# Pairwise attention over groups of 48: gates in quarter-wide rows beside the scores, masks built late, a 376-wide last step

**Trace summary.** How to read it: one execution, slowest core, us unless ns; L and a number is a source line. 1 busy time by engine, 2 the same in 40 slices (tenths; PEclk the granted TensorE clock), 3 DMA queues, 4 the chain that set the end, 5 groups by cost and what they waited for, 6 DMA issues and landing times.

```text
span 868.7 us, 20305 instructions
## 1 busy us (share of the span) xinstructions
PE 732.3 (84%) x7438; PEld 288.2 (33%) x7438; DVE 839.5 (97%) x298; ACT 728.6 (84%) x2544; POOL 787.9 (91%) x462
## 2 busy tenths in 40 slices
PE   4888888888888888888898888888988888888886
PEld 1333333333333333333333333333333333333332
DVE  6999999999999999999999999999999999999997
ACT  4887789788889777898888797788898777978887
POOL 7999989899999899899999998999999898989992
PEclk9999999999999999999999999999999999999999
DMA  3112211111212111111121112122112121211431
GB/s 43 35 37 38 36 32 37 38 30 38 41 28 41 38 30 36 32 37 37 33 41 36 32 38 37 30 36 40 30 37 42 30 36 34 36 36 30 120 108 50
DMA packets 14493, 34.70 MB, mean 40 GB/s; under 512 B 6140, under 2 KB 6336, under 8 KB 14480
## 3 DMA queue, kind: packets, MB, share of 16 engines
q0 software_dynamic: 9216, 25.37, 16.5%
q1 hardware_dynamic: 5264, 9.18, 3.4%
HBM read 29.99 MB, written 4.48 MB: 40 GB/s over the span
## 4 chain that ended last, share of the span: by engine, by line
DVE 49%; issue 24%; PE 14%; ACT 11%; DVEq 1%; DMA 1%; ACTq 0%; POOL 0%
DVE pairs L361 49%; PE score L433 8%; ACT pairs L506 6%; PE score L426 4%; ACT hidden L540 2%; PE members L409 2%; ACT ringed L495 1%; ACT all_gates L526 0%; DMA gathered<-in_table_dram,soon_idx 0%; DVEq L158 0%; ACT ringed L496 0%; DVEq L355 0%; DMA raw_soon<-in_r_group_dram 0%; ACT firsts_table L490 0%; DVE last_sums L372 0%
## 5 line engine op out<-in xcount | busy, mean ns | idle before, releaser
L361 DVE TENSOR_TENSOR pairs<-members,ringed 128x3312 f32<-128x3312 f32 (+2 forms) x256 | 826.9, 3304 | 17.6 <-ACT ringed L496 17.4
L433 PE MATMUL score<-pairs,weights 128*32 128x376 f32 x6144 | 553.2, 507 | 49.6 <-ACT gates L522 45.1
L270 POOL TENSOR_TENSOR pairs<-ringed 128x2208 f32<-128x2208 f32 (+1 forms) x128 | 528.1, 4126 | 23.3 <-ACT ringed L496 21.3
L506 ACT ACTIVATE pairs<-ringed 128x47 f32<-128x47 f32 (+1 forms) x2048 | 472.6, 327 | 0.0
L433 PEld LDWEIGHTS score<-pairs,weights 128*32 128x32 f32 x6144 | 189.7, 114 | 329.4 <-issue 299.1
L252 POOL DMA_INDIRECT gathered<-in_table_dram,person_idx x186 | 180.5, 971 | 38.4 <-issue 32.8
L409 PE MATMUL members<-ident,gathered 128*128 128x128 f32 (+1 forms) x512 | 128.4, 303 | 75.3 <-DVE pairs L361 72.3
L540 ACT ACTIVATE hidden<-score,bias 128x1128 f32<-128x1128 f32 x127 | 152.6, 1202 | 18.8 <-PE score L433 17.9
L409 PEld LDWEIGHTS members<-ident,gathered 128*128 128x128 f32 (+1 forms) x512 | 70.7, 138 | 197.6 <-issue 146.9
L522 ACT ACTIVATE gates<-score,bias 128x1128 f32<-128x1128 f32 x31 | 37.2, 1201 | 106.9 <-PE score L426 106.9
L274 POOL TENSOR_TENSOR pairs<-ringed 128x184 f32<-128x184 f32 x128 | 76.5, 598 | 0.0
(11 more groups left out here) (63 smaller groups left out, 23.2 us busy)
## 6 DMA issues: line engine op xcount, KB each, us to landing
gathered<-in_table_dram,person_idx POOLq DMA_INDIRECT x186, 3.5
sum_rows<-hidden SPq DMA_DIRECT2D x124, 17.6 KB
gate_rows<-gates SPq DMA_DIRECT2D x31, 70.5 KB, 2.0
all_gates<-gate_rows SPq DMA_DIRECT2D x1, 1692.0 KB, 7.7
all_sums<-sum_rows SPq DMA_DIRECT2D x1, 1692.0 KB, 13.2
all_gates<-gate_rows SPq DMA_DIRECT2D x1, 493.5 KB, 4.3
all_sums<-sum_rows SPq DMA_DIRECT2D x1, 493.5 KB, 5.3
raw_rows<-in_r_group_dram SPq DMA_DIRECT2D x1, 96.0 KB, 2.4
```

Source lines behind the costliest of these rows:

```text
L270: nc.gpsimd.tensor_tensor(rows_of(q % 2, k0, ROWS + 1 - k0), repeated(ringed[:, q, :, HEADS:G], ROWS + 1 - k0), ring_from(q, k0, ROWS + 1 ...
L361: nc.vector.tensor_tensor(rows_of(q % 2, k0, nk), repeated(here[:, :, HEADS:G], nk), ring_from(q, k0, nk), ALU.mult).then_inc(done, 1)
L433: last = nc.tensor.matmul(score[CT * t:CT * (t + 1), q % 2, s, 0:SEG], weights[:, c, :], pairs[:, q % 2, c, t, s * SEG:(s + 1) * SEG], sta ...
L506: last = nc.scalar.activation(pairs[:, q % 2, c, t, col:col + G - 1 - a], ringed[:, q, u, a + 1:G], ACT.Copy, scale=ringed[:, q, u, a:a + 1])
```

**Timings so far.**

| what | value |
|---|---|
| median of 3 runs | 870.02 us (867.8 to 870.47) |
| profiled execution, its own time | 870.39 us |
| its span in the trace | 868.7 us |
| VectorE (DVE) busy | 839.5 us, 97% |
| GpSimd (POOL) busy | 787.9 us, 91% |
| TensorE (PE) busy | 732.3 us, 84% |
| ScalarE (ACT) busy | 728.6 us, 84% |

**Task.**

```python
B, G, D, HID = (512, 48, 256, 30)
first = jnp.sum(first_embed[group][..., 0], axis=1)
v = person_embed[group]
iu, ju = np.triu_indices(G, k=1)
e = v[:, iu, :] * v[:, ju, :]
h = jax.nn.sigmoid(jnp.einsum('bpd,dh->bph', e, W1) + b1)
a = jax.nn.sigmoid(jnp.einsum('bph,ho->bpo', h, W2) + b2)[..., 0]
a_hat = jax.nn.softmax(a, axis=1)
second = jnp.einsum('bpd,bp,d->b', e, a_hat, p)
return jax.nn.sigmoid(first + second) * 2.0 - 1.0
```

**Change tried.** Three things change together. First, gates: a step's gates are made in two halves of two quads, each pair segment cut into quarters of 94 columns, so that a quad's 1128 gates fill 12 rows x 94 columns. They are written to columns 376 to 469 of the even score set, which no score uses, ahead of the transposes in the program of an even quad, and ScalarE reads them right behind that quad's `hidden`. One half is stored by six transfers. Second, GpSimd builds its masks behind the last product instead of ahead of the first. Third, in the last step gates and sums lie in 96 partitions x 376 columns, the last quad's segments are taken in the order 0, 2, 1, VectorE takes 15 rows of each quad, the early fetch and two of the exponents move some steps ahead, and the quotient of the last groups is made after a matmul has brought their sums to the other groups' partitions. `XH` is 0, so the new head scores are an empty loop, and the row counts of the pairs stay as they were.

```diff
-    ROWS_DVE_LAST = (16, 16, 16, 16)
+    ROWS_DVE_LAST = (15, 15, 15, 15)
...
+    PQ = 2
+    GATE_ROWS = max(SEGS, STEP_QUADS)
+    QUARTER = SEG // QB
+    TAIL = SEGS * CT
+    EARLY_STEP = STEPS - 5
+    LAST_ORDER = (0, 2, 1)
...
-        gate_w = sb("gate_w", [P, CT])
+        w2_col = sb("w2_col", [P, 1])
+        gate_w = sb("gate_w", [P, GATE_ROWS, CT])
-        gates = sb("gates", [P, PAIRS])
+        gates = sb("gates", [P, 2, PQ, QUARTER])
+        gates_of = score[:, 0, 0:PQ, SEG:SEG + QUARTER]
+        last_gates_of = members[0:TAIL, 0, P:P + SEG]
...
+        def half_before(n, q):
+            if q == 0 and not is_first(n):
+                return n - 1, 1
+            if q == PQ and not is_last(n):
+                return n, 0
+            return None
...
+                def store_gates(n, h):
+                    for qq in range(PQ):
+                        quad_rows = gate_rows[bass.ds(STEP_B * n + QB * (PQ * h + qq), QB), :]
+                        for s in range(SEGS):
+                            part = quad_rows[:, s * SEG:(s + 1) * SEG].rearrange("t (j w) -> j t w", w=QUARTER)
+                            sp.dma_start(part, gates[s:P:GATE_STRIDE, h, qq, :]).then_inc(s_gateout[h], 16)
...
-                    if not is_last(n):
-                        sp.wait_ge(s_gates_read, n + 1)
-                        sp.dma_start(gate_rows[bass.ds(STEP_B * n, STEP_B), :],
-                                     gates[0:P:GATE_STRIDE, :]).then_inc(s_gateout, 16)
+                        if half_before(n, q):
+                            store_gates(*half_before(n, q))
...
-                nc.vector.tensor_scalar(gate_w[:, :], gate_w[:, :], 0.25, None, ALU.mult)
+                for t in range(QB):
...
+                    nc.vector.tensor_scalar(own, one, 0.25, None, ALU.mult)
...
-                def make_gates(n, s):
-                    for q in range(STEP_QUADS):
-                        last = nc.tensor.matmul(score[CT * q:CT * (q + 1), gate_set(n), s, 0:SEG], gate_w[:, :],
-                                                hidden[:, q, s * SEG:(s + 1) * SEG], start=True, stop=True)
-                    return last
+                def make_gates(h):
+                    for qq in range(PQ):
+                        for s in range(SEGS):
+                            for j in range(QB):
+                                at = s * SEG + j * QUARTER
+                                nc.tensor.matmul(gates_of[CT * j:CT * (j + 1), qq, :], gate_w[:, s, :],
+                                                 hidden[:, PQ * h + qq, at:at + QUARTER],
+                                                 start=(s == 0), stop=(s == SEGS - 1))
+                def make_last_gates(q, s):
+                    return nc.tensor.matmul(last_gates_of[CT * s:CT * (s + 1), :], gate_w[:, q, :],
+                                            hidden[:, q, s * SEG:(s + 1) * SEG], start=(q == 0), stop=(q == STEP_QUADS - 1))
...
                 def step(n):
                     for q in range(STEP_QUADS):
-                        if q == 1:
-                            if not is_first(n):
-                                pe.wait_ge(s_gates_read, n)
-                        elif not (is_first(n) and q == 0):
+                        if not (is_first(n) and q < 2):
                             pe.wait_ge(s_read, quads_to(n, q - 2))
                         pe.wait_ge(s_first_seg, quads_to(n, q))
-                        scored = [make_scores(q, 0)]
+                        first = make_scores(q, 0)
...
+                        if half_before(n, q):
+                            pe.wait_ge(s_read, quads_to(n, q - 1))
+                            make_gates(half_before(n, q)[1])
                         pe.wait_ge(s_edve, quads_to(n, q))
                         if not beyond(n, q + 2):
                             transpose_quad((q + 2) % STEP_QUADS, n + 1 if q < 2 else n + 2)
                         pe.wait_ge(s_epool, quads_to(n, q))
-                        scored.append(make_scores(q, 1))
+                        make_scores(q, 1)
                         pe.wait_ge(s_eact, quads_to(n, q))
...
-                        if q == 0 and not is_first(n):
-                            pe.wait_ge(s_read, quads_to(n, -1))
-                            for s in range(SEGS):
-                                last = make_gates(n - 1, s)
-                            last.then_inc(s_gates, 1)
+                        make_scores(q, 2).then_inc(s_score, 1)
                 pe.wait_ge(s_masks, 1)
...
+                def read_gates(n, h):
+                    if not is_first(n):
+                        act.wait_ge(s_gateout[h], 16 * PQ * SEGS * n)
+                    return nc.scalar.activation(gates[:, h, :, :], gates_of, ACT.Tanh, bias=bias2[:, :])
...
-                        if q == 0 and not is_first(n):
-                            read_gates(n - 1)
...
+                        last = nc.scalar.activation(hidden[:, q, :].rearrange("p (s w) -> p s w", s=SEGS),
+                                                    score[:, q % 2, :, 0:SEG], ACT.Tanh, bias=bias1[:, :])
+                        if half_before(n, q):
+                            last = read_gates(*half_before(n, q))
+                        last.then_inc(s_read, 1)
```

More of the change, by code:

```diff
@@ L30, in group_scores_program @@
     PAIRS = G * (G - 1) // 2
+    XH = 0
     HEADS = 2
-    RN = G - HEADS
-    ROWS = RN // 2 - 1
-    HALF = RN // 2
+    LEAD = XH + HEADS
+    RN = G - LEAD
+    ROWS = (RN - 1) // 2
+    HALF = RN // 2 if RN % 2 == 0 else 0
     HALF_AT = ROWS * RN
     HEADS_AT = HALF_AT + HALF
+    X_AT = HEADS_AT + sum(G - 1 - XH - a for a in range(HEADS))
     RING = G + ROWS
@@ L61, in group_scores_program @@
     assert D == CH * P and PAIRS == SEGS * SEG and SEG <= 512 and GT * P == OB * G and 2 * QB * G == 3 * P and 1 + HID <= CT
-    assert STEPS * STEP_B == B and TILE_ROWS == STEPS * 2 * GT and HEADS_AT + 2 * G - 3 == PAIRS
+    assert STEPS * STEP_B == B and TILE_ROWS == STEPS * 2 * GT and X_AT + sum(G - 1 - a for a in range(XH)) == PAIRS
+    assert GATE_ROWS <= GATE_STRIDE and STEP_QUADS == 2 * PQ and 2 * SEG <= X_AT and SEG + QUARTER <= 512
     assert ROWS_FIRST < min(ROWS_DVE + ROWS_DVE_LAST) and max(ROWS_DVE + ROWS_DVE_LAST) < ROWS
@@ L131, in group_scores_program @@
         s_read = sem("s_read")
-        s_gates = sem("s_gates")
-        s_gates_read = sem("s_gates_read")
         s_sumout = [sem(f"s_sumout{q}") for q in range(STEP_QUADS)]
-        s_gateout = sem("s_gateout")
+        s_gateout = [sem(f"s_gateout{h}") for h in range(2)]
         s_last_score = sem("s_last_score")
@@ L204, in fetch_early @@
                 def fetch_early(steps_done, done, pieces):
-                    sp.wait_ge(s_gateout, 16 * steps_done)
+                    for s in s_gateout:
+                        sp.wait_ge(s, 16 * PQ * SEGS * steps_done)
                     for s in s_sumout:
@@ L228, in step @@
                                          hidden[0:P:CT, q, :]).then_inc(s_sumout[q], 16)
-                    if not is_last(n):
-                        sp.wait_ge(s_gates_read, n + 1)
-                        sp.dma_start(gate_rows[bass.ds(STEP_B * n, STEP_B), :],
-                                     gates[0:P:GATE_STRIDE, :]).then_inc(s_gateout, 16)
-                with sp.Fori(0, STEPS - 2) as n:
+                        if half_before(n, q):
+                            store_gates(*half_before(n, q))
+                step(0)
+                with sp.Fori(1, EARLY_STEP) as n:
                     step(n)
@@ L238, in _ @@
                              for dst, rows in ((all_gates, gate_rows), (all_sums, sum_rows))])
-                step(STEPS - 2)
+                with sp.Fori(EARLY_STEP, STEPS - 1) as n:
+                    step(n)
                 step(STEPS - 1)
@@ L284, in _ @@
                     gather_odd(o)
-                nc.gpsimd.memset(spread[:, :], 0.0)
+                for n in range(STEPS):
+                    for q in range(STEP_QUADS):
+                        multiply(n, q)
+                        o = 2 * n + (q + 1) // 2 + 1
+                        if n == 0 and q == 1:
+                            pool.wait_ge(s_idx, 1)
+                        if 2 <= o < 2 * STEPS:
+                            (gather_even if q % 2 else gather_odd)(o)
                 nc.gpsimd.memset(group_of[:, :, :], 1.0)
-                nc.gpsimd.memset(oct_of[:, :], 1.0).then_inc(s_ident0, 1)
+                nc.gpsimd.memset(oct_of[:, :], 1.0)
+                nc.gpsimd.memset(spread[:, :], 0.0).then_inc(s_ident0, 1)
                 pool.wait_ge(s_ident0, 2)
-                nc.gpsimd.affine_select(out=spread[:, :], in_=spread[:, :], compare_op=ALU.not_equal, fill=1.0,
-                                        base=GATE_STRIDE * LATE, pattern=[[-GATE_STRIDE, P]], channel_multiplier=1)
                 groups8 = group_of[:, :, :].rearrange("p j (o g) -> p j o g", g=OB)
@@ L300, in _ @@
```

(93 more changed lines are left out.)

103 lines of the change are left out of this document (55 added, 48 removed).

**Estimate beforehand.** VectorE's pair products were taken to bound the loop. From 870.0 us, 13 for loop waits and 1 at the end were subtracted and 0.3 added at the start, giving 856.3 us; predicted 856, range 850 to 871.

**Outcome.** Faster: a run takes 1.8% less time than it did.

The changed kernel takes 853.08 us (median of 4 runs, 852.87 to 854.17) against 869.34 us for the kernel before in the same comparison: ratio 0.9819, 95% interval 0.9804 to 0.9835, so faster by 1.8%.

What follows compares the result with a forecast made beforehand.

Steps and rivals of the forecast that it cites:

- VectorE's 15 waits of 1.16 us are what there is to gain: Ahead of a step's fourth quad: VectorE's waits on the `ringed` copy total 17.4 us, of which about 13 would go.
- The waits come from TensorE's idle 1.46 us for the read of the gates, and from ScalarE's 1.20 us: After a step's first quad: gates, their read and TensorE's idling delay the copy; 1.46 us goes, ScalarE regains about 0.9.
- Each half of the gates costs TensorE an estimated 2 us: Ahead of the third quad's and next step's first transposes: each half's matmuls take 2 us, with 1 to 2 to spare.
- The rival: gates ahead of the transposes make VectorE wait twice a step, 889 us: Loop: VectorE waits 1.2 us in each of 31 steps, 37 us in place of 17.4; chance of slower 0.15.
- The end gains 1 us: Kernel's end: narrower last sum and exponent save about 0.9 us each, 3.1 us of masks stand in the way; 1 gained.
- The start loses 0.3 us: Kernel's start: four small gate-weight operations on VectorE cost 0.3 us.

**Why the prediction was right, and where its reasons were not.**

The main cause of the 1.8% is that the gates of a whole step no longer stand in one block of 2.08 us in TensorE's program between the first and the second quad's scores, so that VectorE's fourth quad has a margin again. VectorE needs two things there: the copy from ScalarE, and the end of the second quad's scores on TensorE, which frees the buffer of pairs. In the kernel before they came at most 0.50 and 0.63 us ahead of need. In 15 steps TensorE's granted clock fell to half (1.2 of 2.4 GHz) during the first quad's scores, which then took 1.7 us longer, and in just these steps VectorE waited 1.16 us. In the changed kernel the two come 1.6 to 3.2 and 2.39 us ahead. Of its 15 stretches at half clock none began on a first quad's scores, but all lay on the way to one of these two releases, on a second or a fourth quad's scores, and 0.70 us or more was left each time.

The block alone was tried with the rest of the old kernel untouched: with two thirds of the gate matmuls left out it took 0.81 us, both margins grew by 1.26 us, and the time fell from 868.33 to 851.09 us. One step of that run had the half clock on the first quad's scores, and VectorE did not wait (the copy came 0.05 us ahead). Its other stretches began elsewhere, as in the changed kernel. Since the old kernel has no wait in a step without such a stretch on the first quad, that shift alone would have ended the waits too, and no run separates it or shows what made it; by the margins the changed kernel didn't need it.

- *VectorE's 15 waits of 1.16 us are what there is to gain.* Right, and the sum of 856 us lay 3 us from the 853.08 measured. The term was too small: 13 us of 17.4 were expected to go, and all 17.4 went. No reason was given for the 4.4 us that should stay, so the 13 is a guess near the truth.
- *The waits come from TensorE's idle 1.46 us for the read of the gates, and from ScalarE's 1.20 us.* This step named the right place, but neither part is the cause by itself. The idle time put back alone into the changed kernel (53.3 us in all) gave 854.71 us, and with the short block the old kernel kept all of it (45.1 us) and lost the waits. ScalarE's queue relieved alone, by moving one operation behind the copy, gave 866.77 us against 868.79: the copy came 1.07 us ahead of need, but the second quad's scores were as late as before, and 12 waits of 1.12 us remained. ScalarE's queue made 1.1 us longer gave 875.27 us against 868.3, with a wait on the copy in every step but the first (half of the gate matmuls were left out in that run as well, which by itself left the block at 2.06 us). So VectorE was held by two queues that the block delays alike (they released it at 294.72 and 294.86 us in one step), and the prediction followed only the one that the trace named.
- *What sets 15 steps apart.* The prediction left this out. In each of them TensorE's granted clock was at half while it made the first quad's scores (4.43 us in place of 2.73 for two of the three segments), so the block of gates came 1.7 us later. The changed kernel has such stretches too, one of them with 48 instructions in 5.69 us where 4.00 is usual, and VectorE waits for none of them.
- *Each half of the gates costs TensorE an estimated 2 us.* It was 1.18 us, 2.36 a step in place of 2.08: for the same columns in a step, the quarter-wide matmuls took 0.28 us more.
- *The rival: gates ahead of the transposes make VectorE wait twice a step, 889 us.* It didn't come. In the kernel before TensorE mostly idled 1.34 us for VectorE ahead of a first quad's transposes, and half of the gates now fills that time; ahead of a third quad's it didn't idle. The copies made from these transposes still came 3.1 and 3.2 us ahead of need (medians).
- *The end gains 1 us.* Wrong in sign for the tail: from the last product to the end it grew from 13.05 to 15.65 us. By the chain of waits, GpSimd's late masks are on it from 835.84 to 840.63, and VectorE then waits 2.4 us for an exponent that ScalarE now makes behind the last gates. That the exponent's new place is the larger part was not tried; with the masks back ahead of the first product the tail was still 15.1 us, and the time 853.75 us. Against it stand the four rows that VectorE no longer makes in the last step, 1.5 us, which the sum had left out.
- *The start loses 0.3 us.* It lost 0.4.

So the predicted -13.7 us met -17.4 us in the traces: the loop's waits gave 4.4 us more than expected, and the rest (start, VectorE's shorter busy time, tail: +0.4 - 3.0 + 2.6) gave nothing where 0.7 us were expected.

**What to carry to other kernels.**

Where a wait has one releaser in the trace, look for what else ends within a few tenths of a microsecond: moving the named one alone shortened a wait from 1.16 to 1.12 us here. Small work for another stage belongs where its engine waits for the bottleneck anyway, and not between two operations that release it. A wait that occurs in some rounds of a loop and not in others asks for what differs in those rounds, here TensorE's clock. Measure the margin of a quiet round, 0.5 us here, against the largest delay of another round, 1.7 us: a change that makes the margin the larger of the two ends the waits.

**What the runs showed of the hardware.**

TensorE's granted clock fell to half in the middle of a busy loop, 19 times before the change and 15 after it, behind a single idle gap of 1.34 to 1.73 us and a run of transposes. In the changed kernel (timeline, then the granted clock by windows):

```profile
412.09 0.99 PE L458 MATMUL members<-ident,gathered 128*128 128x128 f32 x4 [1.73 <-DVE pairs L405]
413.01 5.69 PE L492 MATMUL score<-pairs,weights 128*32 128x376 f32 x48
```

```profile
413.00:414.00 1.00, 1.00 (x9) 0.55 0.27 71
414.00:415.00 1.00, 1.00 (x12) 0.50 0.02 6
```

Elsewhere the same idle time was followed by full clock (behind another 1.73 us ahead of 450.82, the next 48 instructions took 4.00 us), so the idle gap doesn't decide it alone.

Leaving out the gate matmuls of two quads of four, which write to other quarters of the array, saved nothing: 2.06 against 2.08 us. Leaving out two segments of three, with all four quarters kept, saved most: 0.81 us. So the quarters ran beside each other. The Trainium skill, "TensorE: Matmul & The Clock Gate", Part 3 (Packing small matmuls — row/col tiling), describes matmuls at different tile positions as running concurrently; this case agrees.

Short operations of VectorE got longer beside GpSimd's mask building: four operations on 32 x 4 elements took 2.24 us beside it and 0.69 without, and at the end of the changed kernel a copy took 0.94 us where it took 0.25 before. With the masks built ahead of the first product that copy took 1.48 us; GpSimd was still at its last product then. One of GpSimd's own selects, which build the masks, took 1.83 us at the end of the changed kernel and 0.86 at the start of the kernel before.

The Trainium skill, "GPSIMD Engine Reference", section 1 (Specifications), says that GpSimd's interfaces to the on-chip memory are shared with VectorE, with contention for some of VectorE's instructions; the durations here agree that there is one, and no run tells which of its conditions it was.
